# Attention output and projection through a shared PSUM bank, row sums in a bank of their own

## The edit

- The attention output (`attend`) and its projection (`project`) are written to `p_c` in turn, not to `p_o`; ScalarE copies the projection to a new SBUF tile `y_s` with two slots (`take_y`), after the exponential of the graph attention, and VectorE reads it from there.
- `p_o`, now free, holds the weighted sum of rows in every tile. Only the last add of a head goes to `acc`, which has two slots in place of four.
- From tile 1 on the third similarity product (the first for the next tile) is made in head 4 in place of head 5.

```diff
@@ -88,7 +88,8 @@
     stored = MH - (first == 0)
     chunks = sum(((first + (h - 2) // MH) // 4 + 1) for h in range(MH) if first or h > 1)
     sims = 2 + 2 * nxt
-    c = outs + stored + MH // 2 + sims + nxt
+    attends = MH if first else MH - 2
+    c = outs + stored + MH // 2 + sims + nxt + 2 * attends
     norms = int(0 < first < NT // 2) + (pieces > 0) + nxt
     return dict(x=4 * outs + chunks, c=c, norm=norms)
 
@@ -100,7 +101,10 @@
 
 
 QUADS = 4
-SUMS = 4
+SUMS = 2
+
+
+SIMS_AT = [{0: 2, 2: 3, 5: 4, 6: 5}, {0: 2, 2: 3, 4: 4, 6: 5}]
 
 
 GROUPS = [(0, 3), (3, 6), (6, 9), (9, 12), (12, 15), (15, 16)]
@@ -138,6 +142,7 @@
         bet = sb("bet", [P, D])
         acc = sb("acc", [P, SUMS, 2 * D])
         o_t = sb("o_t", [P, P])
+        y_s = sb("y_s", [P, 2, D])
         xn2 = sb("xn2", [P, D])
         xn2_t = sb("xn2_t", [P, P])
         gout = sb("gout", [P, GH, GD])
@@ -231,8 +236,7 @@
 
         src_ready, zeroed = sem("src_ready"), sem("zeroed")
         kv_ready, s_ready, max_ready = sem("kv_ready"), sem("s_ready"), sem("max_ready")
-        aexp_ready, ot_ready, otc_ready = sem("aexp_ready"), sem("ot_ready"), sem("otc_ready")
-        y_ready, y_free, res_ready = sem("y_ready"), sem("y_free"), sem("res_ready")
+        aexp_ready, y_ready, y_free, res_ready = sem("aexp_ready"), sem("y_ready"), sem("y_free"), sem("res_ready")
 
         x_ready, x_free, pt_used, c_ready, c_free = sem("x_ready"), sem("x_free"), sem("pt_used"), sem("c_ready"), sem("c_free")
         row_in = [sem(f"row_in{k}") for k in range(TOPK)]
@@ -501,8 +505,14 @@
             def attend_copies(t, h, chunks):
                 for g in range(chunks):
                     take_x()
-                act.wait_ge(ot_ready, nth(t, h))
-                nc.scalar.activation(o_t[:], p_o[:, 0:P], ACT.Copy).then_inc(otc_ready, 1)
+                take_c(o_t[:], p_c[:, 0:P])
+
+            def take_y(t, h):
+
+                if not (isinstance(t, int) and t == 0 and h < 2):
+                    act.wait_ge(y_free, nth(t, h) - 2)
+                take_c(y_s[:, h % 2, :], p_c[:, 0:P])
+                tell(y_ready)
 
             def store_kv(t, h, quad):
 
@@ -624,6 +634,8 @@
                         attend_copies(t, h - 2, chunks_of(first, h - 2))
                     if h < pieces:
                         graph_exp(t, h)
+                    if first or h > 1:
+                        take_y(t, h - 2)
                     if h + 1 < pieces or pieces == MH:
                         graph_relu(t, h + 1, (0, 1))
                     if first == 0 and h == GH:
@@ -633,8 +645,9 @@
                                scale=float(D) ** -0.5)
                     if h == (4 if first else 5) and nxt:
                         take_c(xn2_t[:], p_c[:, 0:P])
-                    if h in (0, 2) or nxt and h in (5, 6):
-                        take_sim(t, {0: 2, 2: 3, 5: 4, 6: 5}[h])
+                    at = SIMS_AT[min(first, 1)]
+                    if h in at and (nxt or at[h] < 4):
+                        take_sim(t, at[h])
                     if choose:
                         choice_copies(t, h + 2)
                     if first == NT // 2 - 1 and h >= GH:
@@ -654,7 +667,9 @@
             store_kv(NT, -1, NT // 4 - 1)
             attend_copies(NT, -2, NT // 4)
             attend_exp(NT, -1, NT // 4)
+            take_y(NT, -2)
             attend_copies(NT, -1, NT // 4)
+            take_y(NT, -1)
 
 
         @block.tensor
@@ -770,7 +785,7 @@
 
             def own_c():
 
-                if not (T["c"].t is None and T["c"].n == 0):
+                if T["c"].now() > 0:
                     pe.wait_ge(c_free, T["c"].now())
                 T["c"].up()
 
@@ -841,6 +856,8 @@
                 nc.tensor.transpose(p_c[:, 0:P], xn2[:], ident).then_inc(c_ready, 1)
                 pe.wait_ge(c_free, T["c"].now())
 
+            keyed = [None]
+
             def similarity(c):
                 own_c()
                 nc.tensor.matmul(p_c[:], xn2_t[:], wcomb[:, c * BANK:(c + 1) * BANK],
@@ -850,9 +867,10 @@
                 pe.wait_ge(row_free, summed(t, h))
                 own_c()
                 nc.tensor.transpose(p_c[:, 0:P], acc[:, h % SUMS, 0:D], ident).then_inc(c_ready, 1)
+                keyed[0] = T["c"].now()
 
             def scores(t, h, chunks):
-                pe.wait_ge(c_free, T["c"].now())
+                pe.wait_ge(c_free, keyed[0])
                 for c in range(chunks):
                     bank = p_s[:, c * BANK:(c + 1) * BANK]
                     last = nc.tensor.matmul(bank, q_t[:, h % MH, :], k_t[:, c, h % MH, :], start=True,
@@ -864,16 +882,14 @@
 
             def attend(t, h, chunks):
                 pe.wait_ge(kv_ready, nth(t, h) + BUFFERS)
-                if not (isinstance(t, int) and t == 0 and h == 0):
-                    pe.wait_ge(y_free, nth(t, h) - 1)
                 blocks(prob, 4 * chunks, lambda m, block_t: nc.tensor.matmul(
-                    p_o[:, 0:P], v[:, m, h % MH, :], block_t, start=(m == 0), stop=(m == 4 * chunks - 1)),
-                    ready={0: nth(t, h, 2, 0), (chunks + 1) // 2: nth(t, h, 2, 1)} if chunks > 1 else {0: nth(t, h, 2, 1)})
-                pe.sem_inc(ot_ready, 1)
+                    p_c[:, 0:P], v[:, m, h % MH, :], block_t, start=(m == 0), stop=(m == 4 * chunks - 1)),
+                    own_c, ready={0: nth(t, h, 2, 0), (chunks + 1) // 2: nth(t, h, 2, 1)} if chunks > 1 else {0: nth(t, h, 2, 1)})
+                pe.sem_inc(c_ready, 1)
 
             def project(t, h):
-                pe.wait_ge(otc_ready, nth(t, h))
-                nc.tensor.matmul(p_o[:, P:2 * P], o_t[:], wo_s[:, h % MH, :], start=True, stop=True).then_inc(y_ready, 1)
+                own_c()
+                nc.tensor.matmul(p_c[:, 0:P], o_t[:], wo_s[:, h % MH, :], start=True, stop=True).then_inc(c_ready, 1)
 
             pe.wait_ge(ld_w, 16)
             nc.tensor.matmul(p_o[:, 0:8], wt_s, ab_s, start=True, stop=True).then_inc(wa_made, 1)
@@ -979,8 +995,9 @@
                         last.then_inc(c_ready, 1)
                     if h == (4 if first else 5) and nxt:
                         xn2_transpose(t + 1)
-                    if h in (0, 2) or nxt and h in (5, 6):
-                        similarity({0: 2, 2: 3, 5: 0, 6: 1}[h])
+                    at = SIMS_AT[min(first, 1)]
+                    if h in at and (nxt or at[h] < 4):
+                        similarity(at[h] % 4)
 
             over_tiles(pe, T, body)
             keys_transpose(NT, -1)
@@ -1141,17 +1158,18 @@
             def combine(t, h, k):
 
                 total = acc[:, h % SUMS, :]
-                bank = 1 if t < 4 else 3 if 8 <= t < 12 else None
-                part = total if bank is None else bank_s[bank][:, 0:2 * D]
+                part = p_o[:, 0:2 * D]
                 dve.wait_ge(row_in[k], nth(t, h) * 16)
                 if k == 0:
-                    if t or h >= SUMS:
-                        dve.wait_ge(kv_ready, nth(t, h) - (SUMS - BUFFERS))
+                    if done[0]:
+                        dve.wait_ge(*done[0])
                     if weighed[0]:
                         dve.wait_ge(dve_step, weighed[0])
                     ins = nc.vector.tensor_scalar(part, rows[:, k, :], wgt[:, h, k:k + 1], None, ALU.mult)
                 else:
                     dve.wait_ge(*done[0])
+                    if k == TOPK - 1 and (t or h >= SUMS):
+                        dve.wait_ge(kv_ready, nth(t, h) - (SUMS - BUFFERS))
                     ins = nc.vector.scalar_tensor_tensor(total if k == TOPK - 1 else part, rows[:, k, :],
                                                          wgt[:, h, k:k + 1], part, ALU.mult, ALU.add)
                 if k % 4 == 3:
@@ -1298,7 +1316,7 @@
                 else:
                     link(nc.vector.reciprocal(prec[:], psum_row[:, b, 0:1]))
                 dve.wait_ge(y_ready, nth(t, h))
-                nc.vector.scalar_tensor_tensor(x1[:, tile, :], p_o[:, P:2 * P], prec[:], x1[:, tile, :],
+                nc.vector.scalar_tensor_tensor(x1[:, tile, :], y_s[:, h % 2, :], prec[:], x1[:, tile, :],
                                                ALU.mult, ALU.add).then_inc(y_free, 1)
                 dve.wait_ge(y_free, nth(t, h))
 
```

## The computation

```python
# graph attention: 4 heads of 32
h = (layernorm(x) @ W).reshape(n, 4, 32)
e = leaky_relu(src[:, :, None] + dst.T[None])            # n x heads x n
out = einsum('nhm,mhd->nhd', softmax(where(adj > 0, e, NEG_INF)), h)
x = x + layernorm(out) * gamma + beta
# product-key attention: 8 heads of 128
xn = layernorm(x)
sim = einsum('pnhd,pkhd->pnhk', xn @ Wq_pk, pk_keys)     # 2 halves x 128 keys
scores, indices = top16_of_pairs(top16(sim[0]), top16(sim[1]))
w = softmax(scores)
k = einsum('nhk,nhkd->nhd', w, keys_table[indices])      # 16 gathered rows
v = einsum('nhk,nhkd->nhd', w, values_table[indices])
a = softmax(causal(q @ k.T / sqrt(128))) @ v
x = x + concat_heads(a) @ Wo
```

## Where the time went without the edit

| what | before |
|---|---|
| time, median of three | 2698.86 us |
| the profiled execution: its own time, its span | 2698.11 us, 2696.3 us |
| mean granted TensorE clock | 0.768 of full speed |
| busy: GpSimd, VectorE | 1987.1 us (74%), 2235.8 us (83%) |
| busy: TensorE, ScalarE | 1859.3 us (69%), 1251.4 us (46%) |
| 2048 gathers on GpSimd | 960 ns each, and 657.5 us idle ahead of them, 611.3 of it "issue" |
| VectorE's adds into `acc`, 960 | 480 ns each |
| VectorE's adds into a `p_s` bank, 896 | 485 ns each |

### Its profile

One profiled execution on the slowest core, in us unless ns is written; L12 is line 12 of the kernel. 1 busy time (PEld: TensorE's weight loads), 2 busy tenths in 40 slices (PEclk: granted clock), 3 DMA queues, 4 the chain that ended last, 5 costly groups with the idle time before them and its releaser, 6 DMA issues.

```text
span 2696.3 us, 37227 instructions
## 1 busy us (share of the span) xinstructions
PE 1859.3 (69%) x9094; PEld 1408.7 (52%) x9094; DVE 2235.8 (83%) x8408; ACT 1251.4 (46%) x2708; POOL 1987.1 (74%) x2056
## 2 busy tenths in 40 slices
PE   7677887877778888888545565554555665675666
PEld 5455565655566666666433343443434444554554
DVE  5888888888888998889878888888878888888884
ACT  5455555555556665656533332333323334333333
POOL 3777777777777777777777777777777777777774
PEclk8667767776778878878767777777777788788778
DMA  3444444444443443433333333333333333333332
GB/s 92 121 116 119 120 117 120 119 118 120 117 117 111 116 117 113 115 100 102 105 104 107 106 107 104 106 105 104 106 106 107 104 104 107 104 105 104 106 104 66
DMA packets 135983, 292.62 MB, mean 109 GB/s; under 512 B 36848, under 2 KB 69232, under 8 KB 135408
## 3 DMA queue, kind: packets, MB, share of 16 engines
q0 software_dynamic: 98304, 268.57, 34.6%
q1 hardware_dynamic: 37200, 21.60, 2.8%
q10 hardware_dynamic: 288, 0.28, 0.0%
HBM read 289.25 MB, written 1.05 MB: 108 GB/s over the span
## 4 chain that ended last, share of the span: by engine, by line
POOL 38%; issue 25%; DMA 14%; PE 10%; DVE 9%; ACT 3%; POOLq 1%; PEldq 0%; DVEq 0%; ACTq 0%
POOL rows L375 38%; DMA rows<-kv,idx 14%; DVE acc L1155 3%; DVE p_s L1155 3%; PE p_c L832 2%; PE p_o L869 2%; PE p_x L791 1%; PE p_s L858 1%; ACT k_t L465 1%; ACT pt L459 1%; PE p_c L759 1%; DVE idx L1251 0%; DVE best L1189 0%; PE p_c L846 0%; PE p_s L825 0%
## 5 line engine op out<-in xcount | busy, mean ns | idle before, releaser
L375 POOL DMA_INDIRECT rows<-kv,idx x2048 | 1966.8, 960 | 657.5 <-issue 611.3
L1155 DVE SCALAR_TENSOR_TENSOR acc<-rows,wgt,acc 128x256 f32<-128x256 f32 x960 | 461.0, 480 | 149.4 <-DMA rows<-kv,idx 136.8
L1155 DVE SCALAR_TENSOR_TENSOR p_s<-rows,wgt,p_s 128x256 f32<-128x256 f32 x896 | 435.0, 485 | 172.1 <-DMA rows<-kv,idx 162.2
L791 PE MATMUL p_x<-cst,prob 128*128 128x128 f32 x1280 | 282.2, 382 | 383.4 <-DVE x L1301 234.7
L869 PE MATMUL p_o<-pt,v 128*128 128x128 f32 x2560 | 463.5, 348 | 24.7 <-ACT pt L459 24.7
L459 ACT ACTIVATE pt<-p_x 128x512 f32<-128x512 f32 x560 | 324.9, 598 | 290.0 <-PE p_x L791 288.1
L869 PEld LDWEIGHTS p_o<-pt,v 128*128 128x128 f32 x2560 | 426.1, 255 | 57.6 <-ACT pt L459 57.6
L791 PEld LDWEIGHTS p_x<-cst,prob 128*128 128x128 f32 x1280 | 225.9, 202 | 399.9 <-issue 380.1
L858 PE MATMUL p_s<-k_t,q_t 128*128 128x512 f32 x640 | 334.0, 655 | 20.9 <-ACT k_t L447 2.1
L832 PEld LDWEIGHTS p_c<-k_t,pt 128*128 128x128 f32 x1920 | 313.0, 248 | 60.1 <-ACT pt L459 53.1
L832 PE MATMUL p_c<-k_t,pt 128*128 128x32 f32 x1920 | 312.3, 320 | 32.9 <-ACT pt L459 32.7
(11 more groups left out here) (180 smaller groups left out, 2711.8 us busy)
## 6 DMA issues: line engine op xcount, KB each, us to landing
rows<-kv,idx POOLq DMA_INDIRECT x2048, 2.8
v<-adj SPq DMA_DIRECT2D x224, 64.0 KB
v<-adj SPq DMA_DIRECT2D x2, 1024.0 KB, 6.3
out<-x SPq DMA_DIRECT2D x16, 64.0 KB
x<-x SPq DMA_DIRECT2D x2, 384.0 KB, 4.6
rows<-wqpk SPq DMA_DIRECT2D x1, 512.0 KB, 10.7
rows<-keys SPq DMA_DIRECT2D x1, 512.0 KB, 12.4
wq_s<-wq SPq DMA_DIRECT2D x1, 512.0 KB, 12.2
```

Source lines behind the costliest of these rows:

```text
L375: nc.gpsimd.indirect_dma_start(out=rows[:, k, :], out_offset=None, in_=kv, in_offset=bass.IndirectOffsetOnAxis(ap=idx[:, h, k:k + 1], axis=0),
L791: last = nc.tensor.transpose(bank[:, i * P:(i + 1) * P], source[:, (4 * g + i) * P:(4 * g + i + 1) * P], ident)
L1155: ins = nc.vector.scalar_tensor_tensor(total if k == TOPK - 1 else part, rows[:, k, :], wgt[:, h, k:k + 1], part, ALU.mult, ALU.add)
```

## Expected

It took GpSimd's gather issue to bound the kernel: 11 us from 16.8 us of waits, plus 2 for the sums, minus 3 for the longer chain and 0.5 at the end, so 2699 less 10, 2689 us, between 2675 and 2701.

## Timing with the edit

New time over old: 0.9928, so faster.

The changed kernel took 2679.21 us (median of six runs, 2676.68 to 2684.56) against 2698.76 us of the kernel before, measured beside it: a ratio of 0.9928 (95% interval 0.9915 to 0.9941), 19.6 us less. The profiled execution has a span of 2677.8 us against 2696.3, and a granted clock of 0.772 against 0.768.

What follows compares the result with a forecast made beforehand.

Steps and rivals of the forecast that it cites:

- The bound: Gather issue on GpSimd, 1.25 us each; tiles 4 to 7 send 15 too few from 700 to 1300 us, 19 us lost.
- VectorE's waits hold back the rows' places: Tiles 4 to 7: a row's place frees only when VectorE has added it, so its waits hold gathers back.
- The similarity product: VectorE's three waits, 16.8 us, vanish with the product one head earlier; some two thirds reach GpSimd, 11 us gained.
- the term of the sums: Sum in PSUM replaces SBUF in tiles 4 to 7 and 12 to 15: adds cost nearly the same, perhaps 2 us gained.
- The longer chain: TensorE and ScalarE through each head: one wait less, one 0.28 us copy and a handover more; counted as 3 us lost.
- The feared opposite case: Tiles 1 to 7: TensorE waits behind the 2 us exponential in every head, net loss 9 us, 2708 us; slower 0.10.
- The tail: At the kernel's end, 0.5 us was counted as lost.

## Looking back

### Why the forecast of a gain was right and its size half of the measured one

The forecast was 2689 us, 10 us less, with a range of 2675 to 2701; measured were 2679.2 us, 19.6 less (ratio 0.9928, 0.9915 to 0.9941). Two parts of the change made the gain, about half each. Building the weighted sum of rows in PSUM in place of SBUF gave about 10 us, as VectorE's adds then no longer lengthen the gathers of GpSimd. Making the third similarity product one head earlier gave 8 to 9 us.

**The bound was read rightly.** It said that GpSimd's gathers at 1.25 us each set the pace and that tiles 4 to 7, with 15 gathers too few from 700 to 1300 us, held 19 us to win. They gave 18.4 us: gathers 513 to 1024 took 663.1 us before and 644.7 after, as near to full rate as the tiles ahead of them (644.5 us).

**How the gathers were lost was read wrongly for the larger part.** The forecast had VectorE's waits hold back the rows' places, which would leave GpSimd idle. But from 720 to 1300 us GpSimd stood idle ahead of its gathers for 141.5 us before, with 447 gathers, and for 140.4 us after, with 461. At 0.305 us for each gather, as after, the 447 need 136 us, so idle time explains some 5 us. The rest, some 13 us, is length: 984 ns for a gather before, 955 after.

**The similarity product, forecast at 11 us, is worth 8 to 9.** The product is made by TensorE and copied by ScalarE, and VectorE needs it to choose the rows of a later head. Three waits of VectorE for it, 16.8 us in all, stood in tiles 4 to 6, as it was made one head before it was wanted. Moved a head earlier in the old kernel, with nothing else, it gave 9 us (0.9969, 0.9956 to 0.9981); put back in the new kernel it cost 7.7 us. So the move was worth about half of the wait, not two thirds; the interval (5 to 12 us) holds both. That the forecast's size comes so near is in part luck, since it counted on idle time of GpSimd alone. In the old kernel's trace the move shortened the gather phase by 11.4 us, and 7.2 of them are gathers that last less long.

**The step that failed is the term of the sums: "the adds cost nearly the same, and I count perhaps 2 us back from GpSimd".** The adds do cost the same (480 and 485 ns). But moving the sum to PSUM is worth about 10 us: building it in an SBUF tile again in tiles 4 to 7 and 12 to 15 of the new kernel cost 9.9 us, and in a kernel with the new route but the old place of the similarity product the move to PSUM gave 11.7 us. The sign was in the trace of before: a gather averaged 984 ns from 720 to 1300 us, and 949 to 954 in tiles 0 to 3 and 8 to 11. The forecast called this "a little longer", while 30 ns over 512 gathers are 15 us on the engine that bounds.

The mechanism is in single rows. Where VectorE is busy with an operation that reads two tensors from SBUF while a gather starts, the gather lasts longer by what is left of that operation less 0.13 us. Of the cases in which an add with its sum in SBUF or one of the two uint16 operations had begun ahead of the gather and still ran 0.13 us into it, this relation holds within 0.03 us in 135 of 154 before, 102 of 112 with the sums put back in SBUF, and 39 of 40 after. The mask, with one tensor input, does the same (14 of 14 before). Taken over the traces of before, after and the six experiments, from 90 to 2640 us, by what VectorE did 0.05 us into the gather (each gather counted once, with the operation that had begun first; a number may be off by some per cent, as neighbouring operations overlap; other operations are left out):

| VectorE's operation | inputs from SBUF | cases | gathers over 1.08 us |
|---|---|---|---|
| none | | 4724 | 1 |
| add, sum read from SBUF (`acc`, or a tile `part_s` in its place) | 2 | 875 | 271 |
| compare and select on uint16, 128x864 | 2 | 644 | 233 |
| mask, 128x512 f32 to bf16 | 1 | 90 | 33 |
| add, sum in the PSUM bank `p_o` | 1 | 842 | 15 |
| graph piece, 128x512, its other input from PSUM | 1 | 1392 | 0 |
| maxima of 128 numbers (MAX8) | 1 | 1039 | 0 |

The 15 long gathers beside an add into `p_o` aren't that add's: in all 15 a uint16 operation (13) or the mask (2) had followed it by 0.01 us into the gather.

By the Trainium skill, page "SBUF — State Buffer", section "🔬 SBUF: two separate sides", VectorE's second port pair is GpSimd's only one, and an operation of VectorE in a two-port mode or with two SBUF inputs holds it to its end against a GpSimd operation that reads SBUF. The traces agree: a gather of the kernel before that started at 831.57 us with 0.36 us left of such an add lasted 0.23 us longer than 0.95, and in a kernel whose sum went by turns through PSUM and SBUF 22 of 95 gathers were long beside adds that read the sum from SBUF, and 0 of 60 beside those that read it from PSUM and wrote it to SBUF. That the access comes 0.13 us after the gather's start is inferred from the durations. Over the whole trace, the time of gathers beyond 0.955 us was 29.1 us before and 12.9 after, 16.2 us of the 22.3 by which the gather phase is shorter. Of the 12.9 us left about 10 come beside the uint16 compare and select, and 1.6 beside VectorE's add of the projection to `x1`, which the change itself made an operation with two inputs from SBUF.

The two parts also touch. It seems that a VectorE that is held up by a late product adds rows out of step, so that more of its adds fall on the start of a gather: adds with the sum in SBUF that had begun ahead of a gather and ran 0.13 us into it number 109 before and 81 with the product alone moved, and of the kernels with SBUF sums in tiles 4 to 7 and 12 to 15, those with the product in head 5 have 62 and 49 long gathers in tiles 4 to 7, those with it in head 4 have 39 and 38. Why steady tiles suffer less was not tried by itself.

**The longer chain, forecast as a loss of 3 us, cost nothing that could be measured.** The output and its projection now share a bank with other work, and ScalarE makes one more copy in each head. With this route alone, the sums in SBUF again and the similarity product in head 5 again, the kernel took 0.2 us less than before (0.9996, 0.9982 to 1.0009). The extra copy is 274 ns, as estimated, but in the steady part GpSimd sets the pace. The feared opposite case, TensorE held in every head behind the 2 us exponential for 9 us in all, is excluded by the same run, whose interval ends at 2.4 us more.

**The tail was forecast 0.5 us longer; in the profiled executions it is 3.8 us longer** (28.8 and 32.6 us from the last gather), and most of that belongs to this one execution, not to the change. In the chain of waits at the end, TensorE's two slow pieces are these (start, duration, what), before:

```profile
2673.49 5.38 PE p_s L858 x8
...
2688.12 1.16 PE p_o L869 x8
```

and after, with ScalarE's part between them:

```profile
2651.19 6.67 PE p_s L876 x8
...
2664.16 0.28 ACT o_t L451
2664.44 0.59 ACT prob L502
2665.04 0.30 issue
2665.33 1.30 ACT prob L502 x3
2666.63 0.18 ACT y_s L451
...
2667.71 2.04 PE p_c L885 x8
```

The last scores take 1.3 us longer at a granted clock of 0.56 (0.69 before), and the last attention 1.6 us longer, as the clock was 0.50 from 2667.71 to 2669.75 us, its lower level (1.2 of 2.4 GHz), and 1.00 in the same piece before. Only some 0.9 us are the route's: the copy of the last projection but one stands on ScalarE behind the exponential of the last head, and the last projection has its own copy at the very end. The other executions bear this out: their tails are 29.4 to 30.7 us in the five other kernels with the new route, and 30.1 us in the old kernel with the similarity product alone moved.

The sum as measured, then: about 10 us for the sums, 8 to 9 for the similarity product, nothing that could be measured for the route. One order of the steps, by the medians, each of them uncertain by some 3 us or more: the route alone 0.2 us, the sums into PSUM on top of it 11.7, the product moved on top of both 7.7, together 19.6.

### What to carry to other kernels

Where one engine issues without a break, a mean duration that is 3% higher in one stretch than in another can be worth more than the waits of the others: multiply it by the count before calling it small, and look at what the other engines run at the start of the long ones. An accumulator that VectorE adds rows to belongs in PSUM while GpSimd gathers, even though VectorE itself gains nothing by it; what counts is that only one tensor input is read from SBUF. Look too at what a change moves the other way, as the add of the projection here, which now costs GpSimd 1.6 us. A tail compared between two single executions should be compared at the same granted clock. A product that is made one step ahead of its use, as here in head 5 for head 6, is late where the chain slips by part of a step (three times here, by up to 6.0 us): make it where there is a whole step to spare.

### What the runs showed of the hardware

- A gather issued by GpSimd took 0.95 us, with few exceptions, unless VectorE was in an operation with two inputs from SBUF, or in the f32 to bf16 mask; then it took 0.95 us plus the rest of that operation from 0.13 us after the gather's start. An add of 0.48 us that writes its result to SBUF but reads the running sum from PSUM did this in 0 of 60 cases.
- The same residual add of 128x128 f32, 0.35 us, left gathers at 0.946 us with its second input in PSUM (44 cases) and brought them to 1.012 us with it in SBUF (105 cases).
- The mask has one tensor input, and still 33 of 90 gathers beside it were long; it handles 512 numbers per partition in 0.42 us, where the graph piece takes 0.68. Both uint16 operations with 864 numbers take 0.60 us and block a gather likewise.
- The first gather starts at 72.8 to 74.4 us in six of the eight profiled executions and at 78.5 and 78.8 us in two (the route alone, and sums in SBUF everywhere). From 20 to 40 us the granted TensorE clock was 0.67 in these two and 0.81 to 0.88 in the six others, so they ran longer at the lower of the two levels (1.2 and 2.4 GHz). The code of the prologue is the same in the kernels with SBUF sums in eight and in all tiles (0.82 and 0.67). Whether this differs from one execution to the next, and adds to the scatter of some 10 us among the runs of one kernel, wasn't tried.
